# Layer 0 of an adaptive-norm expert stack: one expert's dense pass replaced by blocks, and a folded router

## The edit

Expert 0 is handled by blocks like the other seven, so the dense phase, its weights, its splits and its sums go, and the lists, one-hots and tables have eight experts in place of seven. The layer norm's scale and shift (gamma, beta) move from VectorE to GpSimd, its normalisation to ScalarE. The logits are no longer computed from the finished z: the router is multiplied by gamma and centred (its mean over the width is taken off), and folded into the adapter as eight more columns of W1 and W2, so that the adapter's second product gives the logits beside its 256 columns; they still have to be scaled by 1/std and get a constant. The pooling masks of layer 1 are made behind the blocks of layer 0 instead of inside the dense phase. The adapter's parameters come in one packed array per language.

```diff
...
-BLOCKS = ((6 * B * SEQ + 7 * (BT - 1)) // BT, B * SEQ // BT + 8, B * SEQ // BT + 8)
+BLOCKS = (((6 * B * SEQ + 8 * (BT - 1)) // BT + 1) // 2 * 2, B * SEQ // BT + 8, B * SEQ // BT + 8)
...
+            def gamma_beta(c):
+                rows = slice(c // (NC // B) * D, (c // (NC // B) + 1) * D)
                 for n in range(c * TPC, (c + 1) * TPC):
-                    gp.tensor_tensor(Z[:, n, :], X[:, n, :], B2C[:, n // TPB * D:(n // TPB + 1) * D], ALU.add).then_inc(s_xb2, 1)
-            gp.wait_ge(s_rows, 16 * 2 * B)
+                    gp.wait_ge(s_xh, n + 1)
+                    gp.tensor_tensor(Z[:, n, :], Z[:, n, :], GAM[:, rows], ALU.mult).then_inc(s_zg, 1)
+                for n in range(c * TPC, (c + 1) * TPC):
+                    gp.wait_ge(s_zg, n + 1)
+                    gp.tensor_tensor(Z[:, n, :], Z[:, n, :], BET[:, rows], ALU.add).then_inc(s_z0, 1)
+            gp.wait_ge(s_cb0, 16 * (2 * B + 1))
             for c in range(NC):
-                plus_b2(c)
+                gamma_beta(c)
...
-            def hidden0(u, f):
...
-            def output0(u, g):
...
+            def fold_means():
+                pe.wait_ge(s_wg, 1)
+                for k in range(KD):
+                    nc.tensor.matmul(FOLD[:, 0], ONE[:], CWR[:, :, k, :], start=k == 0, stop=k == KD - 1)
+                for b in range(B):
+                    for k in range(KD):
+                        last = nc.tensor.matmul(FOLD[:, 1, b, :], CBET[:, b, k:k + 1].broadcast_to([P, P]), Rr[0][:, k, :],
+                                                start=k == 0, stop=k == KD - 1)
+                last.then_inc(s_red, 1)
+            def fold_w2():
+                pe.wait_ge(s_wg, 2)
+                for b in range(B):
+                    for k in range(KD):
+                        last = nc.tensor.matmul(FOLD[0:A0R, 2, b, :], CW2T[:, b, k, :], CWR[:, b, k, :],
+                                                start=k == 0, stop=k == KD - 1)
+                last.then_inc(s_red, 1)
             def ah(c, bank):
                 b = c // (NC // B)
                 pe.wait_ge(s_tlo, TC0[f"x{c}"] + KD)
                 for k in range(KD):
-                    w = slice(b * KD * A0 + k * A0, b * KD * A0 + (k + 1) * A0)
-                    last = mm3(PS[0:A0, bank, :], W1h[:, 1, w], W1l[:, 1, w], TAh[:, k, c * CH:(c + 1) * CH],
+                    w = slice((b * KD + k) * A0R, (b * KD + k + 1) * A0R)
+                    last = mm3(PS[0:A0R, bank, :], W1h[:, 1, w], W1l[:, 1, w], TAh[:, k, c * CH:(c + 1) * CH],
                                TAl[:, k, c * CH:(c + 1) * CH], k == 0, k == KD - 1)
                 last.then_inc(s_ch, 1)
-            def ay(c, banks):
+            def au(c):
                 b = c // (NC // B)
                 pe.wait_ge(s_clo, CLO0[0] + c + 1)
-                w = slice(256 + b * D, 256 + (b + 1) * D)
+                if c:
+                    pe.wait_ge(s_lgu, c)
+                w = slice(W1C + b * UW, W1C + (b + 1) * UW)
                 for j in range(TPC):
-                    mm3(PS[:, banks[j // 2], (j % 2) * D:(j % 2 + 1) * D], AHh[c][:, j * P:(j + 1) * P],
-                        AHl[c][:, j * P:(j + 1) * P], W1h[0:A0, 1, w], W1l[0:A0, 1, w], True, True).then_inc(s_cy, 1)
...
+                    if c:
+                        pe.wait_ge(s_cyf, (c - 1) * TPC + j + 1)
+                    mm3(PS[:, j, 0:UW], AHh[c][:, j * P:(j + 1) * P], AHl[c][:, j * P:(j + 1) * P],
+                        W1h[0:A0R, 1, w], W1l[0:A0R, 1, w], True, True).then_inc(s_cy, 1)
...
             pe.wait_ge(s_const, 7)
-            xt(0, (6, 7))
-            xt(1, (4, 5))
+            xt(0, (4, 5))
+            xt(1, (6, 7))
+            fold_means()
+            fold_w2()
             pe.wait_ge(s_csplit, 1)
-            ah(0, 6)
-            ah(1, 4)
-            ay(0, (7, 6))
-            xt(2, (0, 1))
-            ay(1, (5, 4))
-            ah(2, 2)
-            zt(0, (7, 6))
-            hidden0(0, 0)
...
-            for u in range(3, 2 * NC):
-                if u + 1 < 2 * NC:
-                    for f in range(FB):
-                        hidden0(u + 1, f)
-                if u == NC:
-                    ranks0()
-                if u == 2 * NC - 1:
-                    expert_slots(1)
-                    expert_slots(2)
-                output0(u, 0)
-                if u == 2 * NC - 1:
-                    expert_slots(3)
-                output0(u, 1)
-            for e in range(4, 8):
+            au(2)
+            au(3)
+            ranks0()
+            for e in range(8):
                 expert_slots(e)
             slots0()
...
+            def normed(c):
+                act.wait_ge(s_rstd, c + 1)
+                for n in range(c * TPC, (c + 1) * TPC):
+                    act.activation(Z[:, n, :], Z[:, n, :], ACT.Identity, bias=SM[:, 2, n:n + 1],
+                                   scale=SM[:, 1, n:n + 1]).then_inc(s_xh, 1)
...
-                    dve.wait_ge(s_lg, 1)
-                    ps = PS[:, 6, 0:NT * E].rearrange("p (t e) -> p t e", e=E)
+                    ps = LG0
+                    link(nc.vector.tensor_tensor(ps, ps, bc(SM[:, 1, :], E), ALU.mult))
...
+            def scale(c):
                 cols = slice(c * TPC, (c + 1) * TPC)
...
+                link(nc.vector.reciprocal(SM[:, 1, cols], SM[:, 0, cols]))
+                nc.vector.scalar_tensor_tensor(SM[:, 2, cols], MV[:, cols, 0], -1.0, SM[:, 1, cols],
+                                               ALU.mult, ALU.mult).then_inc(s_rstd, 1)
+            def fold_router():
+                dve.wait_ge(s_craw, CRAW[0])
+                shape = [P, B, KD, 8]
+                nc.vector.tensor_tensor(CWR, Rr[0][:].unsqueeze(1).broadcast_to(shape),
+                                        CGAM.unsqueeze(3).broadcast_to(shape), ALU.mult).then_inc(s_wg, 1)
+                link(nc.vector.tensor_tensor(CB0[:], CB1R, ident[0:A0R, A0R - 1:A0R].broadcast_to([A0R, B]), ALU.add))
+                dve.wait_ge(s_red, 1)
+                nc.vector.tensor_tensor(C0[:], FOLD[:, 1], BR[0][:].unsqueeze(1).broadcast_to([P, B, 8]), ALU.add)
                 for k in range(KD):
-                    dve.wait_ge(s_thi, TC0[f"z{c}"] + k + 1)
-                    lo(TBlv[:, k, c * CH:(c + 1) * CH], PS[:, banks[k], :], TBhv[:, k, c * CH:(c + 1) * CH]).then_inc(s_tlo, 1)
+                    last = nc.vector.scalar_tensor_tensor(CWR[:, :, k, :], FOLD[:, 0], -1.0 / D, CWR[:, :, k, :], ALU.mult, ALU.add)
+                last.then_inc(s_wg, 1)
+                dve.wait_ge(s_wg, 2)
+                w1 = CR0[:, :, 0:KD * A0R]
+                h, l = (x[:, 1, 0:W1C].rearrange("p (b n) -> p b n", b=B) for x in (W1h, W1l))
+                link(nc.vector.tensor_copy(h, w1))
+                lo(l, w1, h).then_inc(s_csplit, 1)
+            def fold_w2():
+                dve.wait_ge(s_red, 2)
+                link(nc.vector.tensor_tensor(CW2[:, :, D:UW], FOLD[0:A0R, 2],
+                                             ident[0:A0R, A0:A0 + 8].unsqueeze(1).broadcast_to([A0R, B, 8]), ALU.add))
+                h, l = (x[0:A0R, 1, W1C:W1C + W2C].rearrange("p (b n) -> p b n", b=B) for x in (W1h, W1l))
+                link(nc.vector.tensor_copy(h, CW2))
+                lo(l, CW2, h).then_inc(s_wg, 1)
...
-            xlo(0, (6, 7))
-            dve.wait_ge(s_craw, CRAW[0])
-            for rows, cols in ((P, slice(0, 256)), (A0, slice(256, 256 + B * D))):
-                link(nc.vector.tensor_copy(W1h[0:rows, 1, cols], CR0[0:rows, cols]))
-                link(lo(W1l[0:rows, 1, cols], CR0[0:rows, cols], W1h[0:rows, 1, cols]))
-            dve.sem_inc(s_csplit, 1)
-            xlo(1, (4, 5))
...
+            xlo(0, (4, 5))
+            fold_router()
+            xlo(1, (6, 7))
+            fold_w2()
+            dve.sem_inc(s_yfree, Y0[3])
             rlo(0)
-            ln(0, (7, 6))
             rlo(1)
-            xlo(2, (0, 1))
...
             rlo(2)
-            zlo(0, (7, 6))
-            nc.vector.tensor_copy(W2h[:, 0, :], W2r[:]).then_inc(s_whi, 1)
-            dve.sem_inc(s_yfree, TPC)
...
             xlo(3, (6, 7))
-            dve.wait_ge(s_small, 16 * N_SMALL)
-            router_split(0)
-            low0(1, 0)
-            low0(1, 1)
+            ln(1)
+            rlo(3)
+            scale(1)
+            ln(2)
...
+            scale(2)
+            ln(3)
+            scale(3)
+            dve.wait_ge(s_rstd, NC)
+            dve.wait_ge(s_lgu, NC)
             lg, pr = softmax(0, 8)
             link(nc.vector.tensor_tensor(pr, pr, bc(SM[:, 7, :], 8), ALU.mult))
             before = SC[:, 2, 0:NT * 8].rearrange("p (t e) -> p t e", e=8)
             term = SC[:, 3, 0:NT * 8].rearrange("p (t e) -> p t e", e=8)
-            link(nc.vector.memset(before, 0.0))
-            def more_likely(j):
+            for j in range(8):
                 pj = pr[:, :, j:j + 1]
                 if j:
```

(171 more changed lines are left out.)

351 lines of the change are left out of this document (78 added, 273 removed).

## The program it belongs to

```python
def _L0_cond_ref(hidden_states, language_ids, W1, b1, W2, b2, gamma, beta):
    h = relu(einsum('bsh,bha->bsa', hidden_states, W1[language_ids]) + b1[language_ids][:, None, :])   # a = 64
    adapted = einsum('bsa,bah->bsh', h, W2[language_ids]) + b2[language_ids][:, None, :]
    x = hidden_states + adapted
    mean = jnp.mean(x, axis=-1, keepdims=True)
    var = jnp.mean(jnp.square(x - mean), axis=-1, keepdims=True)
    normed = (x - mean) * jax.lax.rsqrt(var + LN_EPS)
    return normed * gamma[language_ids][:, None, :] + beta[language_ids][:, None, :]

def _L0_ffn_ref(x, Wr, br, W1, b1, W2, b2):       # 8 experts, 256 -> 1024 -> 256
    probs = jax.nn.softmax(x @ Wr + br, axis=-1)
    ...                                           # keep: experts in order of probability while their sum < 0.8
    gate = probs * keep
    h = jax.nn.relu(jnp.einsum('bth,ehf->betf', x, W1) + b1[None, :, None, :])
    y = jnp.einsum('betf,efh->beth', h, W2) + b2[None, :, None, :]
    return jnp.einsum('bte,beth->bth', gate, y)
```

## Where the time went without the edit

| what | value |
|---|---|
| time, median of 3 (range) | 1224.77 us (1224.4 to 1230.38) |
| profiled execution, its own time | 1225.25 us |
| span of its trace | 1223.6 us |
| mean granted TensorE clock | 0.924 of full |
| PE busy / DVE / ACT / POOL | 88% / 76% / 52% / 42% |
| PE, busy tenths in 40 slices of 30.6 us | 6689876999999999999996754999868958889896 |
| HBM read / written | 158.01 MB / 33.18 MB |
| chain that ended last | PE 69%, DVE 12%, DMA 6%, issue 6% |

### Its profile

The page is one execution under the profiler, slowest core; times in us unless marked ns, Lnnn a source line. Parts: engine busy times, 40 slices in busy tenths (PEclk is TensorE's granted clock), DMA queues, the critical chain, the costliest instruction groups (busy, mean ns, idle before and its releaser), DMA issues.

```text
span 1223.6 us, 25730 instructions
## 1 busy us (share of the span) xinstructions
PE 1073.2 (88%) x7824; PEld 1002.1 (82%) x7824; DVE 928.4 (76%) x1607; ACT 639.8 (52%) x1358; POOL 508.2 (42%) x345
## 2 busy tenths in 40 slices
PE   6689876999999999999996758999868958889896
PEld 4478766999999999999995548999668956678785
DVE  6766796888888888888884967877548856877695
ACT  3334325677676766767653346765246635223221
POOL 5000004787888888788762004552036740000000
PEclk8799987999999999999997667999879988999899
DMA  7300126677777787777843037673356754030202
GB/s 194 100 29 4 59 100 234 205 225 237 231 225 254 205 254 233 228 236 220 256 88 87 31 116 286 204 255 91 101 190 229 248 161 155 7 100 23 92 14 70
DMA packets 82620, 191.90 MB, mean 157 GB/s; under 512 B 16882, under 2 KB 57602, under 8 KB 70274
## 3 DMA queue, kind: packets, MB, share of 16 engines
q1 hardware_dynamic: 60642, 151.01, 36.3%
q0 software_dynamic: 21920, 40.21, 13.5%
HBM read 158.01 MB, written 33.18 MB: 156 GB/s over the span
## 4 chain that ended last, share of the span: by engine, by line
PE 69%; DVE 12%; DMA 6%; issue 6%; POOL 2%; ACT 2%; SPq 1%; POOLq 1%; DVEq 0%; ACTq 0%
PE ps L817 22%; PE ps L818 21%; PE ps L819 21%; DMA z_tok<-in_L_w 2%; PE ps L946 2%; DMA y_rows<-w_raw,slot_rows 2%; DVE hidden_lo L1766 1%; POOL w_raw L707 1%; PE ps L829 1%; DVE x_tok L2107 1%; POOL y_rows L725 1%; DVE featA_lo L1766 1%; DMA z_tok<-y_rows 1%; DVE featB_lo L1766 1%; DVE z_tok L2503 1%
## 5 line engine op out<-in xcount | busy, mean ns | idle before, releaser
L1509 ACT ACTIVATE hidden_f<-ps,b_block 128x256 f32<-128x256 f32 x432 | 221.2, 512 | 178.6 <-PE ps L819 171.4
L707 POOL DMA_INDIRECT x_tok<-z_gate_rows,slot_rows x76 | 209.0, 2750 | 232.0 <-DVE slot_rows L1941 158.7
L1510 ACT ACTIVATE hidden_hi<-ps,b_block 128x256 fp32r<-128x256 f32 x432 | 222.9, 516 | 0.0
L1766 DVE TENSOR_TENSOR hidden_lo<-hidden_f,hidden_hi 128x512 fp32r<-128x512 f32 x284 | 184.0, 691 | 33.1 <-ACT hidden_hi L1510 17.6
L817 PE MATMUL ps<-w_hi,featA_hi 128*128 128x256 f32 (+1 forms) x628 | 180.8, 288 | 8.7 <-ACT hidden_hi L1510 4.1
L818 PE MATMUL ps<-w_lo,featA_hi 128*128 128x256 f32 (+1 forms) x628 | 179.9, 287 | 0.0
L819 PE MATMUL ps<-w_hi,featA_lo 128*128 128x256 f32 (+1 forms) x628 | 179.8, 286 | 0.0
L817 PE MATMUL ps<-featB_hi,hidden_hi 128*128 128x256 f32 x616 | 176.0, 286 | 3.4 <-DVE hidden_lo L1766 3.4
L818 PE MATMUL ps<-featB_lo,hidden_hi 128*128 128x256 f32 x616 | 173.8, 282 | 0.0
L819 PE MATMUL ps<-featB_hi,hidden_lo 128*128 128x256 f32 x616 | 172.7, 280 | 0.0
L735 POOL DMA_INDIRECT x_rows<-w_raw,slot_rows x76 | 126.7, 1667 | 36.2 <-issue 21.9
(11 more groups left out here) (478 smaller groups left out, 2940.0 us busy)
## 6 DMA issues: line engine op xcount, KB each, us to landing
scratch<-in_L_w SPq DMA_DIRECT2D x48, 1024.0 KB
z_tok<-in_L_w SPq DMA_DIRECT2D x29, 1024.0 KB
x_tok<-in_L_w SPq DMA_DIRECT2D x19, 1024.0 KB
b_block<-in_L_ffn_b POOLq DMA_DIRECT2D x60, 128.0 KB
z_tok<-y_rows SPq DMA_DIRECT2D x12, 512.0 KB, 5.4
z_tok<-in_L_w SPq DMA_DIRECT2D x12, 512.0 KB
scratch<-in_L_w SPq DMA_DIRECT2D x12, 512.0 KB
z_rows<-z_tok SPq DMA_DIRECT2D x8, 512.0 KB, 2.9
```

The costliest lines, as they stand in the source:

```text
L707: gp.indirect_dma_start(XBL[L][:, k, tt, :], None, ZD if L else ZD0, bass.IndirectOffsetOnAxis(ap=TOK[:, q * BTT + tt:q * BTT + tt + 1], a ...
L1509: act.activation(HF[:, f // 2, part], ps, func, bias=b1)
L1510: act.activation(HTh[:, k, f // 2, part], ps, func, bias=b1).then_inc(s_hhi[L], 1)
L1766: return nc.vector.tensor_tensor(out, full, hi.bitcast(F32), ALU.subtract)
```

## Timing with the edit

About level: a run takes 0.44% less time than it did.

The changed kernel took 1221.57 us (median of 20, 1217.58 to 1227.12), the kernel before 1227.97 us (20 runs, 1219.76 to 1231.66). The ratio, estimated over all these executions, is 0.9956, 95% interval 0.9943 to 0.9970 (the medians alone give 0.9948): faster, by 5 to 6 us, where 25 had been forecast. Executions of one kernel spread over 10 to 12 us, so this pair can't place the 3 us between its 3.2 and the 6.4 of the medians.

The account below looks back on a forecast made before the run. Layer 0 was taken as bound by TensorE, its blocks waiting for VectorE's slot list; for 44 blocks 1224.8 - 98 + 71 + 2 = 1200 us (42 blocks: 1176). Predicted 1199 us, range 1172 to 1216.

Parts of the forecast that it names:

- 98 us off ahead of the blocks: Ahead of layer 0's blocks: dense work removed, so they start in effect at 101 instead of 199.5, 98 us gained.
- Block count and price: Layer 0: expert 0 needs 5 or 6 blocks, 42 or likelier 44 instead of 38; six at 11.83 us, 71 us.
- The list at 91: Conditioning ahead of the blocks: a bare chain of small VectorE steps has the slot list ready at 91, before 181.2.
- forecast to end at 42: Conditioning: four layer norm chunks of 3.4 us each, from about 19, with splits, scales and square roots, until 42.
- the forecast was 49 us: Layer norm to list: softmax and top-p until 55, ranks and masks until 68, one-hots (18.2 us) and last matmuls until 91.
- instead of 52: GpSimd in the conditioning: gamma and beta, 32 operations, end near 52, ahead of the list.
- The blocks start 10 us behind the list: Layer 0's start: blocks begin in effect some 10 us behind the list, at 101, as weights are no longer awaited.
- Masks behind the blocks cost 2 us: Behind layer 0's last block: pooling masks, once hidden in the dense phase, mostly fall into an idle stretch; 2 us stay.

## Afterwards

### Why the prediction was wrong: it forecast 25 us where 6 came

The direction was right and the size was four times too large. The forecast took 98 us off ahead of the blocks and put 71 us of blocks and 2 us of masks back on. Two steps of the first term failed: the chain of small steps up to the slot list was put 9.7 us too short, and the start of the blocks behind the list 10.6 us too short. The main cause of the small gain: what the change takes off the front, it mostly puts back as blocks, and what it leaves there runs with TensorE idle. The slot list came 80.5 us earlier (100.75 instead of 181.24), while the blocks for expert 0 took 71.0 us, measured by leaving six blocks out (layer 0 ended at 570.9 instead of 641.9 and the time fell to 1153.0 us). The remainder of 9.5 us was cut to 2.7 in the profiled pair by a slightly slower start of the blocks (2.4) and by a longer passage to layer 1 behind them (4.4); between the medians of 20 executions it was 6.4.

**Block count and price: right.** Expert 0's share was forecast as 44 blocks in place of 38, six at 11.83 us, 71 us. 44 ran, and six cost 71.0 us.

**The list at 91: it was ready at 100.75.** This step was too short by 9.7 us, 9.2 of them in the conditioning: the layer norm was forecast to end at 42 and VectorE went on to softmax at 51.2. From there to the list the forecast was 49 us, and 49.5 were measured, each part of it within 0.6. GpSimd's scale and shift ended at 59.8 instead of 52, which cost nothing, as they were still 41 us ahead of the list. I had added up VectorE's durations from the trace before and had left ScalarE out. The change gives ScalarE two more evictions in each chunk (nine extra rows, which take as long as the other 64):

```profile
18.18 0.68 ACT L1525 ACTIVATE scratch<-ps,cond_b 9x512 f32<-9x512 f32 x1
18.77 0.66 ACT L1526 ACTIVATE featA_hi<-ps,cond_b 9x512 fp32r<-9x512 f32 x1
```

Doubling that pair delayed softmax by 4.5 us, so the pair itself plausibly accounts for about that much. Changing ScalarE's order, with relu and copy ahead of square root and normalising, brought the list 2.9 us forward. Together that is about 7 of the 9.7 us, if the two add, which wasn't tried; where the rest comes from is not shown.

**The blocks start 10 us behind the list: it was 20.6** (their end less 11.83 us for each block, less the time of the list). This was the largest miss, 10.6 us. I took it that the start before (18.2 us) was long because the second block's weights were awaited, and that this would go. That wait did go, but it was worth at most 2.9 us: from the first block's transposes to the third's it took 22.6 us before and 19.7 after. In the other direction the first block's gathers, with 46 GB/s of traffic in their window before, now met the second step's weights: 251 GB/s, and 11.3 us from list to transposes instead of 6.5. With those weights held back it was 8.0 us, and layer 0 ended 3.1 us earlier (0.8 of it from an earlier list); the other 1.5 us are a first gather that takes longer on GpSimd, for a reason not shown.

The remainder is what the first block needs to get through, and this I had not counted. From its transposes to its last result it takes 29.9 us before and 27.0 after:

```profile
217.04 0.61 DVE L2051 TENSOR_SCALAR w_raw<-w_raw,block_gates 128x256 f32<-128x256 f32 x2
```

```profile
138.49 0.60 DVE L1903 TENSOR_SCALAR w_raw<-w_raw,block_gates 128x256 f32<-128x256 f32 x2
```

That is more than two blocks at the steady pace, because the second block's first products run in between. The first block's last result therefore came 36.4 us behind the list before and 38.3 after. The start of the blocks, reckoned as their end less 11.83 us for each of the 44, is at 121.35, and the first block's last result lies 17.7 us behind that; a start 10 us behind the list would thus have needed this result some 28 us behind it. Only a part of the 27.0 us is a start at low pace: the granted clock was 0.50 and 0.55 in the windows from 108 to 113 and 113 to 118 us, the 1.2 GHz level for nearly all of it, after TensorE had done nothing from 102 to 112. I estimate this at 3 us, from some 32 products of 256 columns that follow each other at 0.21 instead of 0.12 us. Another 1.8 us are a wait for evictions that stand behind a weight split on ScalarE (1.91 us from 124.3). The trace before shows the low clock too (0.50 from 188 to 193). The Trainium skill (DMA: Bandwidth & Descriptors, "Queues, rings and completion order") says that each DMA engine takes turns between its queues packet by packet; the 3.3 us that the weights cost the gathers agree with sharing of that kind, and no run here separates the queues.

**Masks behind the blocks cost 2 us: they cost 3.8.** The passage to layer 1 grew from 11.0 to 15.4 us; with the masks back ahead of the blocks it was 11.6 us and the time 1219.22 us (ratio to the kernel before 0.9914). The other 0.6 us of the longer passage are not explained. The masks run partly in the wait for the last scatter and the reload, as forecast, but what follows them on VectorE feeds TensorE ahead of its transposes, and I hadn't counted that chain.

**What I forecast as 98 us was 78.** The sum was 98 off, 71 on, 2 on: 25 us. Measured it is 78.1 off (80.5 less 2.4), 71.0 on and 4.4 on: 2.7 us in the profiled pair. The steps missed by 9.7, 10.6 and 2.4, all the same way, because each had been added up as an ideal chain, without waits for other engines or the first block's own way through them.

It also helps to see why the two large terms nearly cancel. The dense phase had 192 products of 512 columns and 384 of 256. In the trace before they follow each other mostly at 0.23 and 0.12 us:

```profile
135.92 0.39 PE L818 MATMUL ps<-featB_lo,w_hi 128*128 128x512 f32 x1
...
136.14 0.40 PE L819 MATMUL ps<-featB_hi,w_lo 128*128 128x512 f32 x1
...
141.34 0.28 PE L818 MATMUL ps<-w_lo,hidden_hi 128*128 128x256 f32 x1
...
141.46 0.28 PE L819 MATMUL ps<-w_hi,hidden_lo 128*128 128x256 f32 x1
```

That makes 44 + 46 = 90 us of TensorE, my estimate from these rows. The blocks cost 71. So only some 19 us of expert work could be saved by skipping tokens, and the logits' matmuls and transposes on top. Against this stands TensorE's idle time ahead of the blocks, 43.7 us before and 68.4 after, up to the first block's transposes. The dense work did hold the small steps back, but TensorE was busy for 144 us of that time; without it the small steps leave TensorE idle for most of theirs.

### What to carry to other kernels

When dense work is laid between the steps of a serial chain, price its removal as work saved minus gaps that now stand empty, not as the stretch that disappears; work out both sums. A bare chain must be added up over all engines that hand to each other (here VectorE, ScalarE, TensorE and the first gather), and a small price for the start should be checked against the same start in the trace at hand: how long the first block takes from its input to its last result. A transfer that used to be held back by something slower starts at once when that goes: look at what it then runs beside.

### What the runs showed that I hadn't expected

- An eviction of 9 x 512 on ScalarE takes as long as one of 64 x 512 (0.66 to 0.68 us against 0.67 to 0.68), so nine more rows doubled its time per chunk. The Trainium skill (ScalarE: Activation LUTs, "Step-by-step: what each stage is for") puts the throughput at one element per cycle and lane; that 9 and 64 rows of 512 columns take the same time agrees.
- The first block's rows reached TensorE 6.5, 8.0 and 11.3 us after the list with 46, 39 and 251 GB/s of traffic in the window. Of this, the part from the second gather's issue on took 4.1, 3.7 and 7.1 us; the part ahead of it took 2.4, 4.2 and 4.2, whatever the traffic.
- Six blocks cost 71.0 us, while the loop's DMA share stood at 0.73 to 0.83 in four windows of 30 us with TensorE busy for all of each: high traffic did not slow a loop whose transfers are issued a step ahead.
